# First attention: scores on two opposite 64x64 corners of TensorE, and an array of its own for the values

### What does this kernel compute?

```python
# x: (64, 64, 128); q = layernorm(x); k = v = context (64, 64, 128)
qk = einsum('bhsd,bhtd->bhst', qh, kh) / sqrt(16)      # 8 heads of 16
C  = qk * D                                            # D from the gates, lower triangle
h  = einsum('bhst,bhtd->bhsd', C / (max(abs(C.sum(-1)), exp(-max_log_D)) + 1e-6), vh)
x  = x + tanh(g_xattn[0]) * layernorm_per_head(h) * out_w
```

### Which lines change?

The transposed context is loaded into an array of its own, `m.context`, and serves as the keys directly. The 128 features lie on 128 partitions, so partitions 0 to 63 hold heads 0 to 3 and 64 to 127 heads 4 to 7; each score matmul of 128x128 weights becomes two of 64x64, one in the corner of rows and columns 0 to 63, one in that of 64 to 127. The padded array, its memsets, its eight copies and their semaphores go; the values are loaded into `m.C` without waiting for the context's readers.

```diff
--- before.py
+++ after.py
@@ -153,7 +153,7 @@
     MASKS, SCORE_BANKS, AHEAD = 4, 3, 2
     G_ROW, MAX_ROW, K = S, S + 3 * NH0, S + 3 * NH0 + 24
     banks = m.ps
-    context = m.C[:, :, :].rearrange("p i f -> p (i f)")
+    context = m.context[:, :]
     def rows_turned(g):
         return m.q_masked[:, MASKS - 1, 512 * g:512 * (g + 1)]
 
@@ -182,23 +182,8 @@
                 sp.dma_start(m.gate_bias[32 * strip:32 * strip + 2 * NH0, :], m.gate_b.unsqueeze(1)).then_inc(sm.bias_in, 16)
             sp.dma_start(m.out_w_rows[:, :], m.out_w.partition_broadcast(P)).then_inc(sm.out_w_in, 16)
 
-            def keys(k):
-                sp.wait_ge(sm.ct_in[k], 16)
-                batches = slice(B // QUARTERS * k, B // QUARTERS * (k + 1))
-                for r in range(2):
-                    src = context[S * r:S * (r + 1), :].rearrange("p (b t) -> p b t", t=S)
-                    sp.dma_start(m.k_pad[S * r:S * (r + 1), batches, r, :], src[:, batches, :]).then_inc(sm.keys_in[k], 16)
-
-            def values(k):
-                sp.wait_ge(sm.context_done, GROUPS // QUARTERS * (k + 1))
-                sp.wait_ge(sm.keys_in[k], 32)
+            for k in range(QUARTERS):
                 sp.dma_start(m.C[:, quarter(k), :], m.ctx_v[:, quarter(k), :]).then_inc(sm.c_in[k], 16)
-
-            keys(0)
-            for k in range(1, QUARTERS):
-                keys(k)
-                values(k - 1)
-            values(QUARTERS - 1)
             sp.wait_ge(sm.sums, 1)
             for k, w in enumerate((m.w_gate, m.w_up)):
                 sp.dma_start(m.gu_raw[:, 3 * k:3 * k + 2, :], w[0:2 * P].rearrange("(c p) f -> p c f", p=P)).then_inc(m.ffn0_loaded, 16)
@@ -227,9 +212,6 @@
         @block.gpsimd
         def _(pool):
             step = Chain(pool, m.const_step)
-            for r in range(2):
-                step.link(pool.memset(m.k_pad[S * r:S * (r + 1), :, 1 - r, :], 0.0))
-            pool.sem_inc(sm.padded, 1)
             step.link(pool.memset(m.ident[:, :], 0.0))
             step.link(pool.affine_select(out=m.ident[:, :], in_=m.ident[:, :], compare_op=ALU.not_equal, fill=1.0,
                                          base=0, pattern=[[-1, P]], channel_multiplier=1))
@@ -592,7 +574,7 @@
 
             def gates_of_keys(g):
                 pe.wait_ge(sm.ct_in[g // 2], 16)
-                pe.matmul(strip(g), m.gate_w[:, 1, :], context[:, cols(g, 512)], start=True, stop=False).then_inc(sm.context_done, 1)
+                pe.matmul(strip(g), m.gate_w[:, 1, :], context[:, cols(g, 512)], start=True, stop=False)
 
             def turn_gates(a):
                 pe.wait_ge(sm.strips_out[a], 1)
@@ -631,11 +613,12 @@
             def scores(n):
                 reach(pe, sm.weighed, n - SCORE_BANKS + 1)
                 pe.wait_ge(sm.q_out, MASKS * (n // GROUP + 1))
-                pe.wait_ge(sm.keys_in[n // QT], 32)
+                out = banks[n % SCORE_BANKS].rearrange("p (k c s) -> p k c s", k=MASKS, c=2)
                 for c in range(2):
-                    ins = pe.matmul(banks[n % SCORE_BANKS].rearrange("p (k c s) -> p k c s", k=MASKS, c=2)[:, :, c, :],
-                                    m.k_pad[:, 2 * n + c].rearrange("p r t -> p (r t)"),
-                                    m.q_masked[:, :, P * n + S * c:P * n + S * (c + 1)], start=True, stop=True)
+                    tokens = slice(P * n + S * c, P * n + S * (c + 1))
+                    for r in range(2):
+                        half = slice(S * r, S * (r + 1))
+                        ins = pe.matmul(out[half, :, c, :], context[half, tokens], m.q_masked[half, :, tokens], start=True, stop=True)
                 ins.then_inc(sm.scored, 1)
 
             def decay(n):
@@ -654,7 +637,6 @@
                                         tile[:, c, k], start=True, stop=True)
                 ins.then_inc(sm.av_done, 1)
 
-            pe.wait_ge(sm.padded, 1)
             for n in range(AHEAD):
                 scores(n)
             for _ in range(LOOP_WARM):
...
-                m.k_pad = sl("k_pad", [P, B, 2, S])
+                m.context = sl("context", [P, TILES * P])
```

More of the change, by code:

```diff
@@ L1861, in build @@
                 m.scope = l0
-                m.at = sems("l0", "dve", "act", "bias_in", "out_w_in", "ident", "padded", "values_clear", "eps_set", "gates_clear", "gates_turned", "context_done", "out_scale", "masks", "operands", "sums", "gate_w",
+                m.at = sems("l0", "dve", "act", "bias_in", "out_w_in", "ident", "values_clear", "eps_set", "gates_clear", "gates_turned", "out_scale", "masks", "operands", "sums", "gate_w",
                             "variance", "root", "normed", "x_turned", "xt_out", "q_out", "gates_done", "gates_out", "value_mean", "values",
@@ L1865, in build @@
                             "rows_in", "row_max", "exp_max", "scored", "decayed", "exped", "weighed", "av_done", "sums_out", "head_var",
-                            "head_root", "hidden", "scaled", "x_added", "pool", "row_stats", "normal", "x_normed", "whole_weights", "turned_weights", x_in=4, c_in=4, ct_in=4, keys_in=4, strips_out=2)
+                            "head_root", "hidden", "scaled", "x_added", "pool", "row_stats", "normal", "x_normed", "whole_weights", "turned_weights", x_in=4, c_in=4, ct_in=4, strips_out=2)
                 def sl(name, shape, dt=F32):
```

### Where does the old version spend its time?

One profiled execution on the slowest core, in us unless ns is written; L12 is line 12 of the kernel. 1 busy time (PEld: TensorE's weight loads), 2 busy tenths in 40 slices (PEclk: granted clock), 3 DMA queues, 4 the chain that ended last, 5 costly groups with the idle time before them and its releaser, 6 DMA issues. The chain is left out here.

```text
span 305.6 us, 5427 instructions; the slowest of 8 cores (302.6 to 305.6 us)
## 1 busy us (share of the span) xinstructions
PE 225.0 (74%) x1892; PEld 149.1 (49%) x1896; DVE 219.5 (72%) x518; ACT 168.9 (55%) x340; POOL 115.8 (38%) x156
## 2 busy tenths in 40 slices
PE   0266884969999999401475617789999669999996
PEld 0021232537776677300232103448798537888875
DVE  5699945967697979787299997683661655877782
ACT  1230796825555878552798728645362126857740
POOL 9788150220255863642765310076900000012211
PEclk9998996679999999955589765995899676999999
DMA  5899960220000000001699635200000000600001
GB/s 163 250 214 192 176 182 7 72 37 1 2 2 2 0 3 3 0 0 22 71 142 314 126 43 78 44 0 2 2 0 4 2 0 5 251 26 0 3 0 34
DMA packets 36423, 18.94 MB, mean 62 GB/s; under 512 B 24836, under 2 KB 32876, under 8 KB 36092
## 3 DMA queue, kind: packets, MB, share of 16 engines
q1 hardware_dynamic: 35068, 18.06, 27.7%
q10 hardware_dynamic: 1328, 0.53, 0.7%
HBM read 15.62 MB, written 0.87 MB: 54 GB/s over the span
## 5 line engine op out<-in xcount | busy, mean ns | idle before, releaser
L636 PE MATMUL banks<-q_masked,k_pad 128*128 128x256 f32 x128 | 38.4, 427 | 0.0
L1598 POOL TENSOR_TENSOR KT<-KT,stage_xt 128x512 f32<-128x512 f32 x6 | 7.8, 1296 | 70.2 <-DVE stage_xt L1627 70.2
L747 ACT ACTIVATE decay<-banks 128x512 f32<-128x512 f32 x32 | 19.0, 597 | 23.3 <-PE banks L643 22.9
L449 DVE TENSOR_TENSOR c_t<-banks,decay 128x512 f32<-128x512 f32 x32 | 22.0, 690 | 9.8 <-ACT decay L747 8.6
L1676 ACT ACTIVATE W_raw<-banks,b_cols 128x512 f32<-128x512 f32 x32 | 21.1, 684 | 10.5 <-PE banks L1698 9.5
L636 PEld LDWEIGHTS banks<-q_masked,k_pad 128*128 128x128 f32 x128 | 23.5, 202 | 3.6
L292 POOL TENSOR_TENSOR values<-C,value_mean 64x1024 f32<-64x1024 f32 x8 | 15.4, 1930 | 24.3 <-DVE value_mean L359 23.7
L653 PEld LDWEIGHTS banks<-values,c_t 128*64 128x64 f32 x512 | 17.9, 140 | 13.6 <-DVE c_t L449 10.2
L653 PE MATMUL banks<-values,c_t 128*64 128x34 f32 x512 | 21.5, 229 | 0.2 <-DVE c_t L449 0.2
L713 ACT ACTIVATE q_masked<-q_masked,q_mask 128x512 f32<-128x512 f32 x32 | 20.7, 712 | 0.0
L1618 DVE TENSOR_TENSOR h_l<-W_raw,h_h 128x512 fp32r<-128x512 f32 x32 | 20.5, 682 | 0.0
(11 more groups left out here) (343 smaller groups left out, 599.4 us busy)
## 6 DMA issues: line engine op xcount, KB each, us to landing
C<-in_ctx_t_dram SPq DMA_DIRECT2D x4, 512.0 KB, 11.1
k_pad<-C SPq DMA_DIRECT2D x8, 256.0 KB, 7.2
C<-in_ctx_v_dram SPq DMA_DIRECT2D x4, 512.0 KB, 6.8
W_raw<-in_W_dram SPq DMA_DIRECT2D x1, 2048.0 KB, 14.5
C<-weight_dram SPq DMA_DIRECT2D x2, 1024.0 KB, 7.0
X<-in_x_dram SPq DMA_DIRECT2D x3, 512.0 KB, 10.3
pos_right<-pos_dram SPq DMA_DIRECT2D x12, 64.0 KB
X<-in_x_dram ACTq DMA_DIRECT2D x1, 512.0 KB, 10.1
```

Source lines behind the costliest of these rows:

```text
L449: dve.tensor_tensor(m.c_t[z][:, :], banks[n % SCORE_BANKS], m.decay[n % len(m.decay)][:, :], ALU.mult).then_inc(sm.weighed, 1)
L636: ins = pe.matmul(banks[n % SCORE_BANKS].rearrange("p (k c s) -> p k c s", k=MASKS, c=2)[:, :, c, :], m.k_pad[:, 2 * n + c].rearrange("p r ...
L747: act.activation(m.decay[n % len(m.decay)][:, :], banks[4 + n % 2], ACT.Exp).then_inc(sm.exped, 1)
```

### How fast was the old version?

| | before |
|---|---|
| time, median of 2 runs | 307.01 us (306.88 to 307.14) |
| profiled execution: its own time / its span | 307.32 / 305.6 us |
| PE / PEld busy | 225.0 / 149.1 us |
| DVE / ACT / POOL busy | 219.5 / 168.9 / 115.8 us |
| DMA packets, MB | 36423, 18.94 |
| packets under 512 B | 24836 |

### Did it help?

The edit hardly moved the run time (-0.46%).

The changed kernel takes 305.35 us in the median of 32 runs against 307.03 us before (31 runs); the ratio is 0.9954, with a 95% interval of 0.9942 to 0.9967, so about 1.4 us less (the plain medians lie 1.7 us apart). The profiled execution took 304.79 us, its span is 303.1 us. Executions in which a core ran long at a lower granted clock than the others are left out of every ratio; with the scores split around the decay this leaves one execution, and that run's profile is read on its seven other cores.

What follows compares the result with a forecast made beforehand. VectorE was taken to set the order in the opening and TensorE to run back to back in the attention loop. 307.0 - 3.5 (opening) + 1.6 (array division in the loop) = 305.1 us, range 301 to 312.

Steps and rivals of the forecast that it cites:

- The opening: Before the attention loop: casts end near 20.5 instead of 27.5 us without GpSimd's memsets, so the loop starts 3.5 us sooner.
- the undisturbed root and group: Opening, VectorE: remaining normalizations and second root, about 8 instructions at 0.28 instead of 0.85 us, -4.5 us.
- What meets the casts instead: Opening, VectorE: the first root and first normalizations meet some of GpSimd's earlier casts and lose about 1 us.
- The sum: Whole kernel: 307.0 - 3.5 (opening) + 1.6 (loop) = 305.1 us; the opening's own part is -4.5 and about +1.
- copies and values' loads would not matter: Opening: the eight removed copies are named among what goes, but no time is set for them or the values' loads.
- four slots: Attention loop, scores: if both corners run at once, a tile has four slots of about 0.21 us, so columns win nothing.
- the price named for its absence: Loop, corners don't overlap: four more slots per tile, 128 x 0.21 = +27 us, about 331 us; no separate chance given.
- The price of another division: Loop, between corner scores and the decay's matmul: emptying the array, estimated 0.05 us per tile, x32 = +1.6 us.
- The rival of half an overlap: Loop scores: passes start in order, one more slot per tile, kernel about 311 us; no separate chance given.

### Why was the prediction right?

The main cause of the measured outcome: the change helps not where it rewrites the matmuls but in the opening, by taking 7.0 us of memsets off GpSimd, and it loses part of that in the loop. With the two memsets alone put back into the changed kernel it took 308.07 us, ratio 1.0041 (1.0013 to 1.0069) to before, where the change itself has 0.9954 (0.9942 to 0.9967). With its scores alone put back to whole-array matmuls, of before's shapes but without the padding, so that the scores are other numbers, it took 304.43 us, ratio 0.9934 (0.9912 to 0.9957).

- **The opening: mechanism right, size too large.** The prediction said that VectorE's normalizations take 0.85 us among GpSimd's casts and 0.28 us without them, that the casts would end near 20.5 us, and that the loop would start 3.5 us sooner. The casts end at 20.26 us, the third group's normalizations take 0.28 us each, and the undisturbed root and group gain 4.70 us where 4.5 was forecast (seven instructions and not eight: three of the root's gain 0.8 us each, four normalizations 0.57). What meets the casts instead, the first root and the first normalizations, was to lose about 1 us and lost 0.68: they begin their normalizations 0.98 us later and do them 0.30 us faster. The lead is 2.66 us all the same. The sum lacked a term of 1.36 us: the first normalizations now fall among the casts, the first transposes start at 20.99 instead of 18.94 us, ScalarE copies them before it takes the second root, and VectorE waits 1.36 us for that root, where before it waited for nothing. -4.70 + 0.68 + 1.36 = -2.66.
- **That copies and values' loads would not matter** was implied by leaving them out of the sum. With the eight copies alone put back the kernel took 305.06 us, ratio 0.9950 (0.9928 to 0.9971), the same as without them.
- **The loop: four slots, right.** The prediction read from the second attention's scores that corners run at once. With both matmuls of a pair put in one corner, so that heads 4 to 7 get no new scores, the kernel took 334.39 us and a tile 2.78 us instead of 1.92. This confirms the overlap, and nearly the price named for its absence: +27 us forecast, +29 measured, about 25.7 of them in the loop and 3.7 ahead of it, where two tiles' scores ran at a granted clock of 0.50. The Trainium skill states in "TensorEngine Tiling (Array Packing)", Key Properties, that different tiles can load weights and multiply in parallel; this case agrees, 1.01 us for eight passes against 1.87.
- **The price of another division: the size right, by a guess.** 0.05 us a tile, 1.6 us in all, was set for emptying TensorE between the corners and the decay's matmul, and no row stood behind the size, so that it came true is luck; measured are 1.92 for 1.87 us a tile and 57.34 for 55.81 us in the loop, 1.53 us. With the scores as whole-array matmuls again, the period was 1.87 us. The named reason, emptying the array, is argued rather than shown: with the scores split into two blocks around the decay a tile took 2.07 us, which shows a fixed price per block of corner matmuls (0.15 us) and none per pass, but not what it consists of. The same section of the Trainium skill says that a change of the tiling mode drains TensorE; a price per block agrees with it.
- **The sum: right, by two misses that offset in part.** 305.1 us was forecast, 305.35 measured; the closeness is in part luck. The opening gave 2.5 us by the cores' median where 3.5 was forecast; 0.4 us nobody had counted came back behind the loop, where VectorE had less left to do when TensorE was done (from the last decay to the end of the stage 21.04 us instead of 21.42); and the measured difference is 1.4 us by the ratio (1.7 by the medians) where 1.9 was forecast.
- **The rival of half an overlap** (311 us, one more slot a tile because passes start in the order of issue) didn't come. With the matmuls issued corner by corner, which would then need seven slots, a tile took 1.93 us and the kernel 305.04.

Open: the second attention, untouched by the change, differs between profiles by up to a microsecond (39.0 to 39.8 us, median over cores). It goes with how long TensorE's granted clock stays at its half level there: 10.2 us on seven of eight cores before and with whole-array scores in the changed kernel, 6.8 us on seven of eight in the changed kernel. No run here isolates why.

### What carries over to other kernels?

When a change deletes work on an engine that is off the critical path, don't ask what that work cost, but what moves forward behind it and whom it then meets: here 7 us of memsets were worth 2.5 us because the casts behind them left most of VectorE's path, and no more than that because they met its first group instead, and with it made ScalarE late, for which VectorE waited 1.4 us. A wait can also hide a loss: 1.57 us of waiting ahead of the first root took up most of what the casts cost there. Packing two half-size matmuls into opposite corners gained no time here over one zero-padded matmul with as many columns (1.92 against 1.87 us a tile); it saves the padding's memory and its preparation, and costs a little per block. Group corner matmuls into one block rather than splitting them around a whole-array one: the split cost 0.15 us a tile.

### What did the runs show of the hardware?

- VectorE's 128x128 normalization from and to SBUF took 0.28 us alone and 0.85 us beside GpSimd's casts of 1.05 us each, while the statistics ran at their usual pace (eight in 1.64 us, beside the casts and without them). The Trainium skill, "SBUF — State Buffer", section "SBUF: two separate sides", tells of an exclusive lock on a port pair that VectorE and GpSimd share, held for a whole instruction; the tripled time agrees, and by the undisturbed statistics not every VectorE instruction needs it.
- Matmuls in different corners don't wait for each other in the order of issue: eight passes took four slots (period 1.93 us) even with one corner's four queued first, where starts in the order of issue, at 0.215 us a slot, would have made it 2.56. The Trainium skill, "TensorE: Matmul & The Clock Gate", section "The mechanism", calls matmuls strictly first in, first out in start and end; here, by the period, the start isn't so, and the measurement decides.
- SBUF-to-SBUF copies of 2.1 MB in 8320 packets under 512 bytes, beside the loads of the opening, left VectorE's timeline from its second root on where it was, to 0.1 us (23.19 against 23.23 us, 24.00 against 24.04).
- In the second attention the granted clock of TensorE was at its half level for 10.2 us on some cores and 6.8 on others, with the same instructions (32 matmuls of 128 columns in that stretch took 5.10 and 4.38 us).
